# Selecting the top query rows in two batches, and issuing each image's row scatters one iteration later

## The diff under test

There are two parts.

1. The selection runs in two batches. `EARLY` = 112 rows (images 0 to 13) are transposed, picked and ranked inside the last steps of stage 1, their VectorE work set between pieces of those steps. The 16 rows of the last two images are done inside the first body of stage 2. Loads of `kv` and `rank` for image 0 are issued before stage 1 has ended, and the second batch's ranks are written to DRAM after the eighth image's loads.
2. GpSimd's `send(x, 0)` and `send(x, 1)`, which stood before the root `nb` and between the roots `nb` and `nc` in iteration `x + 2`, are now both issued in iteration `x + 3`, after the two bias sums `x1_plus` and `xf_plus` and before the two roots; the loop has one more iteration.

```diff
 # GpSimd, body(it): a, f, x = it, it - 1, it - 2
                 if 0 <= f < IMGS:
                     xf_plus(f)
-                if 0 <= x < IMGS:
-                    send(x, 0)
+                if 0 <= x - 1 < IMGS:
+                    send(x - 1, 0)
+                    send(x - 1, 1)
                 if 0 <= f < IMGS:
                     rstd("nb", f)
-                if 0 <= x < IMGS:
-                    send(x, 1)
-                if 0 <= f < IMGS:
                     rstd("nc", f)
...
-            for it in range(2, IMGS + 2):
+            for it in range(2, IMGS + 3):
                 body(it)
 # TensorE, end of stage 1
-            step(IMGS, new=False, ahead=False)
-            step(IMGS + 1, new=False, mid=False, ahead=False)
-            pe.wait_ge(S["score"], 2 * IMGS)
-            for t in range(TILES):
-                ins = pe.transpose(A[:, across(t)], score[:, t, :], ident)
-            inc(ins, "pk_mm")
+            step(IMGS, new=False, ahead=False, picks=True)   # score_tr(G, 0, EARLY) ahead of norm_tr
+            norm_tr(IMGS - 1)
+            qkv(IMGS - 1)
+            rank_tr(psum[:, 1, :], 1, EARLY)
+            sampled(IMGS - 1, False)
 # TensorE, start of stage 2
-            pe.wait_ge(S["pk_out"], 9)
-            for t in range(TILES):
-                ins = pe.transpose(B[:, across(t)], pk_out[:, across(t)], ident)
-            inc(ins, "pk_mm")
-            pe.wait_ge(S["p2_in"], 16 * 7)
-            pe.wait_ge(S["init"], 7)
-            body(0, ffn=False, mix=False, late=False)
+            pe.wait_ge(S["init"], 7)
+            score_tr(D, EARLY, BH)
+            body(0, ffn=False, mix=False, late=False)
+            pe.wait_ge(S["p2_in"], 16 * 7)
             body(1, mix=False, late=False)
+            rank_tr(psum[:, 2, :], 2, BH - EARLY)
             body(2, late=False)
+            pe.wait_ge(S["rank_tok"], 2)
 # VectorE, end of stage 1
-            step(IMGS, new=False, ahead=False)
+            probs_out(IMGS - 1, 2)
+            scores_in(0, G, 1)
+            rounds(0, 0, 2)
+            second(IMGS - 2)
+            rounds(0, 2, ROUNDS)
+            heads_out(IMGS - 1)
+            ranks(0)
+            query_scores(IMGS - 2)
+            ranks_back(0)
+            residual(IMGS - 1)
             step(IMGS + 1, new=False, mid=False, ahead=False)
 # VectorE, start of stage 2
             hot_tokens(0)
-            body(0, ffn=False, mix=False, late=False)
+            scores_in(1, D, 3)
+            rounds(1, 0, 2)
+            bdq_out(0)
+            rounds(1, 2, ROUNDS)
+            att_max(0)
+            ranks(1)
+            att_scale(0)
+            onehot(0)
+            ranks_back(1)
+            ctx_out(0)
+            hot_tokens(1)
 # SyncE: loads of image 0 and the first rank write go ahead of the last keeps
+            load_kv(0, 0)
+            load_kv(1, 0)
+            load_kv(2, 0)
+            keep_kv(IMGS - 2)
+            sp.wait_ge(S["pk_out"], 9)
+            sp.dma_start(d_rank[0:EARLY, :], pk_out[0:EARLY, :]).then_inc(S["p2_in"], 16)
+            keep_norm(IMGS - 1)
+            sp.wait_ge(S["p2_in"], 16)
+            load_rank(0)
+            keep_kv(IMGS - 1)
...
+            with sp.Fori(0, IMGS // 2) as i:
+                next_image(i)
+            sp.wait_ge(S["pk_out"], 18)
+            sp.dma_start(d_rank[EARLY:BH, :], pk_out[0:BH - EARLY, :]).then_inc(S["p2_in"], 16)
```

More of the change, by code:

```diff
@@ L193, in build @@
         pk_score = sb("pk_score", [P, SIDE, SIDE])
+        EARLY = (IMGS - 2) * AH
         pk_top = sb("pk_top", [P, 8])
@@ L411, in load_up @@
                 sp.dma_start(up_raw[:, 0, :], src).then_inc(S["up_in"], 16)
[L413 to L441, removed]
             def load_rank(im):
@@ L467, in load_x1, with next_image @@
                 sp.dma_start(x1[:, :], src).then_inc(S["x_in"], 16)
+            for im in range(2, 5):
+                next_x(im)
+            keep_norm(0)
+            keep_kv(0)
+            keep_norm(1)
+            load_up(0)
+            with sp.Fori(5, IMGS - 1) as i:
+                next_x(i)
+                keep_kv(i - 4)
+                keep_norm(i - 3)
+                keep_up(i - 5)
+                load_up(i - 4)
+            next_x(IMGS - 1)
+            for im in range(IMGS - 5, IMGS - 2):
+                keep_kv(im)
+                keep_norm(im + 1)
+            sp.wait_ge(S["kept_norm"], 16 * (IMGS - 1))
+            sp.wait_ge(S["kept_kv"], 16 * (IMGS - 2))
             load_kv(0, 0)
             load_kv(1, 0)
-            load_rank(0)
-            load_kv(2, 0)
-            with sp.Fori(0, IMGS - 1) as i:
+            load_kv(2, 0)
[4 more added lines that the diff above has]
+            sp.wait_ge(S["p2_in"], 16)
+            load_rank(0)
+            keep_kv(IMGS - 1)
+            keep_up(NE)
+            sp.wait_ge(S["wtab"], 16 * (NE + 1))
+            for at, n in enumerate((0, NE - 1, NE)):
+                src = d_tab[n * P:(n + 1) * P, 0:2 * FF]
+                sp.dma_start(up_hi[:, at, :].bitcast(F32), src[:, 0:FF]).then_inc(S["p2_in"], 16)
+                sp.dma_start(up_lo[:, at, :].bitcast(F32), src[:, FF:2 * FF]).then_inc(S["p2_in"], 16)
+            def next_image(i):
                 load_kv(0, i + 1)
@@ L478, in _ @@
                 load_kv(2, i + 1)
+            with sp.Fori(0, IMGS // 2) as i:
+                next_image(i)
+            sp.wait_ge(S["pk_out"], 18)
+            sp.dma_start(d_rank[EARLY:BH, :], pk_out[0:BH - EARLY, :]).then_inc(S["p2_in"], 16)
+            sp.wait_ge(S["p2_in"], 16 * 8)
+            sp.wait_ge(S["kept_norm"], 16 * IMGS)
+            sp.wait_ge(S["kept_kv"], 16 * IMGS)
+            with sp.Fori(IMGS // 2, IMGS - 1) as i:
+                next_image(i)
             load_x1(IMGS - 1)
@@ L875, in body, with ranks_out @@
                     gelu(x, 1, 1)
-            act.wait_ge(S["pk_mm"], 2)
-            inc(act.activation(rank_tok[:, :, 0:BH], B[:, 0:TOK].rearrange("p (t c) -> p t c", t=TILES), ACT.Copy), "rank_tok")
+            def ranks_out(bank, n, lo, hi):
+                act.wait_ge(S["pk_mm"], 2 * n)
+                inc(act.activation(rank_tok[:, :, lo:hi],
+                                   bank[:, 0:TILES * (hi - lo)].rearrange("p (t c) -> p t c", t=TILES),
+                                   ACT.Copy), "rank_tok")
+            ranks_out(psum[:, 1, :], 1, 0, EARLY)
             body(0, ffn=False, mix=False, late=False)
             body(1, mix=False, late=False)
+            ranks_out(psum[:, 2, :], 2, EARLY, BH)
             body(2, late=False)
@@ L1086, in sampled, with score_tr, rank_tr, step @@
                 inc(ins, "ss_mm")
-            def step(im, new=True, mid=True, old=True, ahead=True):
+            def score_tr(bank, lo, hi, copied=0):
+                pe.wait_ge(S["score"], 2 * hi // AH)
+                after(pe, "pt_act", copied)
+                for t in range(TILES):
+                    ins = pe.transpose(bank[0:hi - lo, across(t)], score[:, t, lo:hi], ident)
+                inc(ins, "pk_mm")
+            def rank_tr(bank, n, count):
+                pe.wait_ge(S["pk_out"], 9 * n)
+                for t in range(TILES):
+                    ins = pe.transpose(bank[:, t * count:(t + 1) * count], pk_out[0:count, across(t)],
+                                       ident[0:count, 0:count])
+                inc(ins, "pk_mm")
+            def step(im, new=True, mid=True, old=True, ahead=True, picks=False):
                 if new:
@@ L1099, in step @@
                     qk(im, 3)
+                if picks:
+                    score_tr(G, 0, EARLY, 3 * IMGS - 2)
                 if old:
@@ L1518, in query_scores, with reorder @@
                                              op0=ALU.mult, op1=ALU.add), "score")
+            pieces = [(0, 0, WS, WS // 2), (1, 0, WS // 2, WS + WS // 2), (1, WS // 2, WS // 2, 0)]
+            def reorder(window, plain, to_plain, name):
+                w5 = window.rearrange("p (w x r c) -> p w x r c", w=2, x=2, r=WS)
+                for w, r0, rn, to_r in pieces:
+                    for x, c0, cn, to_c in pieces:
+                        src, dst = w5[:, w, x, r0:r0 + rn, c0:c0 + cn], plain[:, to_r:to_r + rn, to_c:to_c + cn]
+                        inc(dve.tensor_copy(dst, src) if to_plain else dve.tensor_copy(src, dst), name)
@@ new lines, in _, with scores_in, rounds @@
+            ROUNDS = TOPU // 8
+            PICK = 2 * ROUNDS + 3
+            def scores_in(n, bank, at):
+                dve.wait_ge(S["pk_mm"], at)
+                reorder(bank[0:(EARLY, BH - EARLY)[n], 0:TOK], pk_score[0:(EARLY, BH - EARLY)[n], :, :], True, "pk_in")
+                dve.wait_ge(S["pk_in"], 9 * n + 9)
+            def rounds(n, lo, hi):
+                rows_of = slice(0, (EARLY, BH - EARLY)[n])
+                flat = pk_score[rows_of, :, :].rearrange("p r c -> p (r c)")
+                for k in range(lo, hi):
+                    if k:
+                        dve.wait_ge(S["pk_c"], PICK * n + 2 * k)
```

(31 more changed lines are left out.)

## What the kernel has to compute

```python
x = x + window_attention(_gn(x))                    # stage 1, 16 images of 16x16x128
t = to_tokens(x)
t = t + _L1_attn_ref(_ln_t(t), ...)                 # stage 2, ProbSparse attention + FFN
t = t + _L1_ffn_ref(_ln_t(t), ...)                  # stage 2 routes each token, stage 3 runs the experts

# in _L1_attn_ref, per image and head (16 images x 8 heads = 128 rows of 256 tokens):
s_samp = jnp.einsum('bhld,bhsd->bhls', Q, K_samp)
M = jnp.max(s_samp, axis=-1) - jnp.mean(s_samp, axis=-1)
_, top_idx = jax.lax.top_k(M, 32)
Q_top = jnp.take_along_axis(Q, top_idx[..., None], axis=2)
...
# in _L1_ffn_ref: two shared experts, and 2 of 8 routed experts for each token
```

## The kernel as it stood

| | us |
|---|---|
| median of 3 runs (lowest to highest) | 901.02 (899.19 to 902.89) |
| profiled execution, its own time | 898.03 |
| span of its trace | 896.2 |

### Its profile

How to read it: one execution, slowest core, us unless ns; L and a number is a source line. 1 busy time by engine, 2 the same in 40 slices (tenths; PEclk the granted TensorE clock), 3 DMA queues, 4 the chain that set the end, 5 groups by cost and what they waited for, 6 DMA issues and landing times.

```text
span 896.2 us, 25329 instructions
## 1 busy us (share of the span) xinstructions
PE 735.4 (82%) x8916; PEld 670.5 (75%) x8917; DVE 539.3 (60%) x1842; ACT 449.1 (50%) x990; POOL 396.4 (44%) x426
## 2 busy tenths in 40 slices
PE   0689988898888886467999999999997489999950
PEld 0578777787777776246888888888887479999950
DVE  1767777777677773446777777777775523333315
ACT  1344455545544553024656666566663246666624
POOL 0444556556655562011555335543454115555540
PEclk9779999989999998568999999999999779999995
DMA  9734455656556544411111112121200425334427
GB/s 285 169 61 106 83 116 115 137 123 131 119 140 154 127 75 87 146 48 48 60 53 58 54 54 63 53 64 48 58 30 19 168 56 150 109 83 135 132 79 269
DMA packets 85400, 91.11 MB, mean 102 GB/s; under 512 B 9420, under 2 KB 69584, under 8 KB 85360
## 3 DMA queue, kind: packets, MB, share of 16 engines
q1 hardware_dynamic: 38864, 56.57, 19.8%
q10 hardware_dynamic: 41888, 25.53, 16.3%
q0 software_dynamic: 4608, 8.47, 2.9%
HBM read 47.59 MB, written 47.29 MB: 106 GB/s over the span
## 4 chain that ended last, share of the span: by engine, by line
PE 48%; issue 16%; DVE 14%; POOL 12%; DMA 5%; ACT 4%; POOLq 1%; SPq 0%; ACTq 0%; DVEq 0%
PE psum L1376 7%; PE psum L949 6%; PE psum L950 5%; PE psum L951 5%; POOL probs_sp L548 5%; PE psum L1172 4%; PE psum L1255 3%; POOL probs_sp L552 3%; DVE wqk L1719 2%; PE psum L1211 2%; DVE gsum L1463 2%; PE psum L1183 2%; DMA wbuf<-expert_scratch 2%; PE psum L1229 1%; DMA samp_i<-in_samp 1%
## 5 line engine op out<-in xcount | busy, mean ns | idle before, releaser
L625 POOL DMA_INDIRECT slot_scratch<-rowb,slot_i x64 | 67.9, 1060 | 153.6 <-DVE slot_i L1798 140.8
L664 POOL DMA_INDIRECT back_scratch<-ybuf,dest x80 | 77.9, 974 | 84.8 <-DVE ybuf L1959 69.9
L548 POOL TENSOR_TENSOR probs_sp<-probs_sp,gmax 128x1024 f32<-128x1024 f32 x32 | 60.9, 1903 | 101.9 <-DVE gmax L1458 101.9
L895 ACT ACTIVATE probs_sp<-psum,wbuf 128x256 f32<-128x256 f32 x160 | 67.0, 474 | 42.9 <-PE psum L951 42.8
L1376 PE MATMUL psum<-wbuf,probs_sp 128*128 128x128 f32 x640 | 78.6, 277 | 0.0
L1376 PEld LDWEIGHTS psum<-wbuf,probs_sp 128*128 128x128 f32 x640 | 75.4, 194 | 0.0
L552 POOL TENSOR_TENSOR probs_sp<-probs_sp,grec 128x1024 f32<-128x1024 f32 x32 | 61.0, 1905 | 28.0 <-DVE grec L1465 28.0
L1450 DVE TENSOR_TENSOR probs_sp<-psum,bias 128x512 f32<-128x512 f32 x64 | 41.1, 685 | 48.9 <-PE psum L996 48.9
L1172 PEld LDWEIGHTS psum<-ew,probs_sp 128*128 128x128 f32 x512 | 63.6, 191 | 6.6 <-issue 4.6
L1172 PE MATMUL psum<-ew,probs_sp 128*128 128x128 f32 x512 | 68.0, 278 | 0.0
L1942 DVE TENSOR_TENSOR xt_lo<-psum,xt_hi 128x256 fp32r<-128x256 f32 x40 | 17.0, 425 | 82.6 <-ACT xt_hi L890 82.6
(11 more groups left out here) (291 smaller groups left out, 2229.9 us busy)
## 6 DMA issues: line engine op xcount, KB each, us to landing
slot_scratch<-pad ACTq DMA_DIRECT2D x16, 1105.0 KB, 9.7
wbuf<-expert_scratch SPq DMA_DIRECT2D x12, 834.0 KB, 7.6
keep_scratch<-pack SPq DMA_DIRECT2D x32, 256.0 KB, 2.7
xall<-keep_scratch SPq DMA_DIRECT2D x64, 128.0 KB, 2.2
expert_scratch<-wbuf SPq DMA_DIRECT2D x11, 512.0 KB, 2.9
xbuf<-slot_scratch ACTq DMA_DIRECT2D x40, 130.0 KB, 2.2
xall<-rank_scratch SPq DMA_DIRECT2D x64, 64.0 KB
up_raw<-in_up SPq DMA_DIRECT2D x11, 256.0 KB, 3.2
```

The costliest lines, as they stand in the source:

```text
L548: inc(pool.tensor_tensor(half_probs(hj), half_probs(hj), per_row(gmax, hj), ALU.subtract), "p_sub")
L625: pool.indirect_dma_start(d_rows_of[:, :], bass.IndirectOffsetOnAxis(ap=slot_i[:, k, t:t + 1], axis=0), rowb[:, t, :], None, bounds_check= ...
L664: pool.indirect_dma_start(d_back[:, :], bass.IndirectOffsetOnAxis(ap=dest[:, b, s:s + 1], axis=0), ybuf[:, b, s, :], None, bounds_check=IM ...
L895: ins = act.activation(acts_of[b][:, c, :], psum[:, hh, (c % 2) * SPAN:(c % 2 + 1) * SPAN], ACT.Gelu, bias=wbuf[:, b, W_B1 + c:W_B1 + c + 1])
```

## On the chip

The kernel now needs 1.7% less time.

The changed kernel takes 889.12 us (median of 20 runs, 877.24 to 902.48) against 902.57 us (20 runs, 894.84 to 922.99) of the kernel before: a ratio of 0.9833, with a 95% interval from 0.9803 to 0.9864, so 1.7% faster. The profiled execution of the changed kernel is one of its longer ones (899.89 us, span 898.0 us), because TensorE was granted less clock in its stage 1 (0.88 over the first 330 us, 0.96 in the trace of the kernel before); so the two traces are compared by the stretches between fixed events, not by their spans.

A forecast was written before the change was run, and what follows sets the result against it. The prediction saw TensorE almost idle for 12.2 us between the stages, and VectorE's chain to the next attention norm running through root nb in stage 2. Sum: 901.0 - 9 - 3 - 1.5 = 887.5 us, between 879 and 897.

The forecast's parts named there:

- 9 us from the selection: Between stages 1 and 2: selection moved beside the stage 1 drain and first attention body, gaining 9 of 12.2 us.
- 3 us from the loop of stage 2: Stage 2 iterations: moving the scatters gains a net 0.2 us each, 3 us in 14.
- 1.5 us at its end: Tail of stage 2: the last image's two roots no longer stand behind scatters, gaining 1.5 us.
- the drain: Last steps of stage 1: the picks hold them up by an estimated 1.5 us.
- the first attention body: Start of stage 2: the rest of the selection beside it costs an estimated 0.5 us.
- the one-hot for the first image: Between the stages: it stays in the chain, as do the last 16 rows' transposes (0.64 us before).
- 0.5 us an iteration from the root nb: Stage 2 loop: without scatters before root nb, VectorE's chain to the next attention norm frees about 0.5 us an iteration.
- ScalarE's wait: Stage 2 loop: ScalarE waits about 1.7 us for the single buffer's scatters; the GELU behind has roughly that slack.
- The feared side: Late scatters make ScalarE's wait reach TensorE by 1 us or more an iteration: 14 to 16 us lost, about 905 us.

## Looking back

### Why the prediction was right, and where its terms were off

The forecast was 887.5 us, from 901.0 us, as 9 us from the selection, 3 us from the loop of stage 2 and 1.5 us at its end; measured were 889.12 us and a ratio of 0.9833. Between the last softmax scaling of stage 1 and stage 3 the traces show 380.77 us before and 367.0 us after, 13.8 us less, where 13.5 us were forecast. That the sums agree this closely is partly luck. The terms behind them were less exact, and stage 3, which the forecast left alone, was 2.5 us shorter in the changed kernel's trace (174.34 us against 176.89); a kernel with neither part of the change, but with the first image's loads issued early, took 174.10 us there.

**The main cause: the selection left the chain between the stages.** From the last softmax scaling to the first matmul of stage 2 the time fell from 38.49 to 28.24 us, and with the selection in two batches alone, the scatters where they had been, it was 28.25 us and the kernel took 890.61 us (ratio 0.9879). The picks for 14 images run mostly in VectorE's gaps while TensorE and GpSimd finish the last image. Issuing the loads of the first image early, with the selection still in one piece, took 2.5 us off (36.01 us); so about a quarter of this gain is the order of the loads, which the prediction did not price by itself. Whole times alone would not single out the selection: with only the scatters moved the kernel took 890.0 us, the same ratio. That it is the larger part is read from the stretches, 10.2 of the 13.8 us.

**Mis-sized: the drain.** The prediction set 1.5 us for the picks holding up the last steps of stage 1, and 0.5 us for the first attention body. At like granted clocks (0.89 and then 0.67 before, 0.90 and then 0.67 in the second execution of the changed kernel) the last layer norm's root comes 15.92 us after the softmax scaling before and 16.52 us changed, and the transposes of the last scores 26.28 and 26.97 us: the picks hold the drain up by 0.7 us. (In the profiled execution the root comes after 15.84 us, at a clock of 1.00, which hides this.) From these transposes to the first matmul of stage 2 it was 12.21 us and is 0.60 us; the transposes (0.58 us) and the one-hot for the first image (0.68 us on VectorE), which the forecast kept one behind the other, run beside each other. From the first one-hot matmul to the root of the first attention norm it is 20.34 us against 20.18: 0.2 us. So the term of 9 us came out at 10.2 us in the chain (10.9 us in the second execution, 27.57 us).

**Missed: the selection makes stage 2 longer.** With the selection alone stage 2 took 343.94 us against 342.28 (340.99 in the kernel with only the loads issued early). The prediction had no such term. In the loop the first VectorE operation of an iteration waits 0.35 us for its own issue instead of 0.25, in all kernels that hold the code of the two batches; the root of the attention norm and GpSimd's sums behind it come 0.1 us later, VectorE's `xf` (the output of that norm) runs beside more of these sums and takes 1.22 us instead of 1.12, and an iteration takes 18.69 us instead of 18.59: 1.3 us in 14. Why that issue takes longer was not tried.

**The loop: the net was nearly right, its two terms were not.** The forecast took 0.5 us an iteration from the root nb, which no longer stands behind two scatters, because VectorE's chain to the next attention norm runs through it; it gave back 0.3 us for ScalarE's wait on the landing scatters, and so had 0.2 us. The root did move up: it starts 0.08 us after its input instead of 0.54. But the period did not hang on that chain. Ahead of `xf` VectorE waits for a product of TensorE, 0.34 us in the kernel before and 0.78 us with the scatters moved alone, so nearly all of the 0.46 us that the root gained went into this wait. What fell is the time of `xf` itself, from 1.12 to 0.90 us, as GpSimd's sums run beside less of it, and with it the iteration, from 18.59 to 18.37 us. The iteration less `xf` is 17.47 us before, with either part alone and with both. One instruction of `xf` takes 0.34 us with no sum beside it and 0.81 us with one beside it for 0.7 us; that the sums are what slows it is inferred from these times. And ScalarE's wait, forecast at 1.7 us and measured at 1.22 us on average (14.6 us in 12), costs nothing: with the copy of the rows put behind the GELUs the wait is gone and the iteration stays at 18.46 us. What is given back is the 0.1 us that the selection's code adds, which leaves 0.14 us, or 2 us in 14 iterations, for 3 forecast; that two wrong terms left nearly the right net is luck. The feared side, a wait that reaches TensorE by 1 us in each iteration, did not come.

ScalarE's wait itself was read off the landing time. The median scatter of 128 rows of 520 bytes landed 2.4 us after its issue, before and after. The Trainium skill (DMA: Bandwidth & Descriptors, Anatomy of one DMA) fits a DMA issued by GpSimd as about 2.0 us and its bytes at 436 GB/s; for these 66.6 KB that is an estimate of 2.15 us, and this case's trace is 0.25 us above it.

**The end: gained and partly given back.** The root nc of image 15 now comes 16.44 us after the root na instead of 17.87, the 1.4 us that the forecast had in mind. Behind it stands what it left out: the scatters of image 14 are issued only then, and the last image's rows wait for them in the one buffer (ScalarE 5.45 us). From that root na to stage 3 the three traces with the scatters in the old place took 43.48, 44.63 and 44.84 us, the three with both parts of the change 42.44, 42.66 (with the copy of the rows put behind the GELUs) and 42.98 us: 0.5 to 2.4 us are gained, 1.6 us in the mean, for 1.5 forecast. With the scatters moved alone it was 39.41 and 41.19 us. Two things differ there in the traces: TensorE's granted clock in 8 us before the last scatters (0.98 and 0.79, against 0.51 twice and 0.79), and the landing of the awaited scatter (2.3 us, against 3.8 to 4.2 us where an instruction packet fell beside it). Where the clock was 0.79 in both, 41.19 and 42.66 us, the 1.5 us between them are also found from the root nc to the last scatter (13.45 and 14.95 us). In all of stage 2 the moved scatters gain 7.0 to 8.4 us by themselves and 4.5 to 5.2 us on top of the selection, and 1 to 3.4 us of that shortfall lie in this end; that the packet is its cause is inferred.

### What to carry to other kernels

A serial step between two pipelines is best cut by what its inputs allow: 14 of 16 images were ready one step earlier, and a busy engine's gaps in the drain took their work at a cost of 0.7 us to the path; price the loads queued behind that step separately, since they may be had for one moved line. When an operation is moved out of a chain, look at what the next link of that chain waits for besides: here an earlier root, by 0.46 us, ended in a longer wait for TensorE's product, and only what TensorE's own wait lost counted. When small parts of a change are timed, fixed events in the traces tell them apart where run times with different granted clocks cannot; the stretches between them must then be compared at like clocks too.

### What the runs showed of the hardware

The granted clock of a one-core program moves between executions, and a stage's time with it by more than this change is worth: up to the last softmax scaling of stage 1 the changed kernel's profiled execution took 356.72 us, and the changed kernel with ScalarE's copy of the rows put behind the GELUs, whose stage 1 is the same, 338.01 us. From 200 to 300 us TensorE was granted 0.78 of full speed in the first (busy for 94.66 us of the 100), and 0.98 to 1.00 in five of the other seven traces. The 0.78 is a mean of two levels that took turns: 27.3 us at 2.4 GHz, in which TensorE was busy for 24.6 us, then 17 us at 1.2 GHz, in which it was busy throughout. Row of that stretch (busy time of PE, PEld, DVE, ACT and POOL, then the clock):

```profile
200.00:300.00 100.00, 94.66 (x1566) 84.75 (x1567) 66.00 (x153) 44.31 (x81) 52.47 (x48) 0.78 0.54 113
```

An operation on VectorE took longer while GpSimd worked beside it. One instruction of `xf` (128x128) took 0.34 us in all 55 cases without a sum of GpSimd beside it, and 0.81 us in the 33 cases with the sum `x1b` beside it for 0.7 us, over the iterations of all eight traces.

Two effects came without an edited line: a loop's first operation was issued 0.10 us later in each iteration where the program held more code, and an instruction packet of 0.02 MB fell beside an awaited scatter, which then landed 1.5 to 1.9 us later. That the place of the code in the program brings either about was not tried. The Trainium skill (Runtime: NRT & Kernel Launch, Instruction fetch mechanics) says that instructions are fetched by DMA in blocks of 16 KiB while the program runs, and that this cost is mostly hidden. The trace agrees on the size (one packet, 0.02 MB); the landing times beside it suggest that it was not free for a scatter in flight.
